# Maxima turned by single-pass matmuls, key tiles added on GpSimd ahead of the sums, value tile in any bank, new orders

**Profile.** The page is one execution under the profiler, slowest core; times in us unless marked ns, Lnnn a source line. Parts: engine busy times, 40 slices in busy tenths (PEclk is TensorE's granted clock), DMA queues, the critical chain, the costliest instruction groups (busy, mean ns, idle before and its releaser), DMA issues.

```text
span 1170.9 us, 25598 instructions
## 1 busy us (share of the span) xinstructions
PE 1096.0 (94%) x9212; PEld 844.8 (72%) x9212; DVE 724.0 (62%) x1787; ACT 648.8 (55%) x1399; POOL 213.4 (18%) x320
## 2 busy tenths in 40 slices
PE   6999999999999999999999968979799998999998
PEld 4778887777766767667665535868688876778887
DVE  3767767677577666775889843443374546846342
ACT  2444445554655654654677635634347686596853
POOL 0102202100000000101211140040240006413233
PEclk8999999999999999999999857988989999899999
DMA  8500000000000000000000004667864521000000
GB/s 298 144 2 1 11 10 10 11 1 12 10 2 1 20 1 2 19 2 1 11 11 11 17 30 148 208 198 223 289 225 145 195 77 33 17 1 11 11 1 20
DMA packets 43179, 71.42 MB, mean 61 GB/s; under 512 B 6768, under 2 KB 30384, under 8 KB 42800
## 3 DMA queue, kind: packets, MB, share of 16 engines
q1 hardware_dynamic: 41008, 65.59, 17.5%
q0 software_dynamic: 2048, 4.20, 1.1%
HBM read 60.39 MB, written 9.18 MB: 59 GB/s over the span
## 4 chain that ended last, share of the span: by engine, by line
PE 73%; DMA 6%; DVE 6%; issue 5%; ACT 5%; SPq 2%; another core or an unknown queue 2%; POOL 1%; POOLq 0%; ACTq 0%; DVEq 0%
PE bank L1255 5%; PE bank L1386 5%; PE bank L1159 5%; PE bank L966 4%; PE bank L916 4%; PE bank L900 4%; PE bank L955 4%; DMA stream_sb<-in_experts 3%; PE bank L1124 3%; PE bank L1143 3%; PE bank L1103 3%; PE bank L1265 3%; PE bank L1009 3%; PE bank L914 2%; PE bank L981 2%
## 5 line engine op out<-in xcount | busy, mean ns | idle before, releaser
L1982 DVE TENSOR_REDUCE nm_sb<-bank 128x1 f32<-128x512 f32 x256 | 161.8, 683 | 47.9 <-PE bank L1124 39.1
L1586 ACT ACTIVATE pb_sb<-bank 128x512 f32<-128x512 f32 x256 | 138.8, 600 | 82.2 <-PE bank L1143 69.8
L1255 PE MATMUL bank<-xgT_sb,stream_sb 128*128 128x128 f32 x736 | 104.0, 294 | 6.9 <-issue 5.1
L2103 DVE SCALAR_TENSOR_TENSOR hb_sb<-bank,stream_sb,gl_sb 128x128 f32<-128x128 f32 x184 | 55.1, 345 | 87.7 <-ACT gl_sb L1634 73.5
L2251 POOL TENSOR_SCALAR rt_sb<-mv_sb 128x2 f32<-128x2 f32 (+1 forms) x64 | 12.8, 200 | 529.2 <-DVE mv_sb L1921 172.9
L1255 PEld LDWEIGHTS bank<-xgT_sb,stream_sb 128*128 128x128 f32 x736 | 95.5, 207 | 12.1 <-issue 8.9
L1817 DVE TENSOR_REDUCE raw_sb<-bank 128x2 f32<-128x512 f32 x128 | 81.2, 685 | 25.1 <-PE bank L927 24.8
L1634 ACT ACTIVATE gl_sb<-bank,stream_sb 128x128 f32<-128x128 f32 x184 | 56.7, 365 | 71.6 <-PE bank L1255 51.5
L1471 ACT ACTIVATE pb_sb<-bank 128x512 f32<-128x512 f32 x128 | 67.9, 598 | 48.9 <-PE bank L955 48.4
L1386 PE MATMUL bank<-fw_sb,hb_sb 128*128 128x128 f32 x576 | 77.5, 278 | 0.1
L1386 PEld LDWEIGHTS bank<-fw_sb,hb_sb 128*128 128x128 f32 x576 | 73.7, 193 | 5.0 <-issue 0.3
(11 more groups left out here) (324 smaller groups left out, 2511.8 us busy)
## 6 DMA issues: line engine op xcount, KB each, us to landing
stream_sb<-in_experts SPq DMA_DIRECT2D x46, 772.0 KB
ctxT_sb<-in_ctxT SPq DMA_DIRECT2D x16, 256.0 KB, 2.7
slots_in<-on_sb SPq DMA_DIRECT2D x2, 1472.0 KB, 9.9
xg_sb<-slots_in SPq DMA_DIRECT2D x46, 64.0 KB
slots_out<-yt_sb SPq DMA_DIRECT2D x46, 64.0 KB
fw_sb<-in_fw SPq DMA_DIRECT2D x6, 384.0 KB
ctxN_sb<-in_ctxN SPq DMA_DIRECT2D x8, 256.0 KB, 2.8
x_sb<-in_x SPq DMA_DIRECT2D x8, 128.0 KB, 5.7
```

Source lines behind the costliest of these rows:

```text
L1255: m = mm(dst[:, (2 * k + i) * P:(2 * k + i + 1) * P], stream[:, a % NW, at + f * P:at + (f + 1) * P], xgT[:, a % NW, :], start=(k == i == ...
L1586: f(pb2[:, n % 3, c, :], tile(("B.st", u, m_, c))[:, :], ACT.Exp, scale=SC2).then_inc(S["B_p"], 1)
L1982: v.tensor_reduce(nm[:, u % 2, n % 2, at:at + 1], tile(("B.score", u, n, c))[:, :], AX.X, ALU.max, negate=True).then_inc(S["B_mx"], 1)
```

**Old kernel.**

| | before |
|---|---|
| median of 3 runs (lowest to highest) | 1174.21 us (1166.0 to 1182.94) |
| the profiled execution: time; span | 1172.67 us; 1170.9 us |
| busy TensorE matmul | 1096.0 us (94%) |
| busy VectorE, ScalarE, GpSimd | 724.0, 648.8, 213.4 us |
| chain that ended last, TensorE | 73% |

**Computes.**

```python
q = split(norm(x) @ Wq) * 64 ** -0.5          # 16 heads of 64
k, v = split(ctx @ Wkv)                       # 256 keys, and a null key
attn = softmax(q @ k.T, axis=-1)              # maxima over the keys, sums of the exponentials
out = layernorm((attn @ v) @ Wout)            # x = x + out
```

**Change tried.** The maxima are written as fp32r, and a matmul against an fp32r identity turns them to rows in place of a transpose of fp32. GpSimd adds the two key tiles of the exponentials of each pair of heads into a new buffer `ps0`, and `A.sum` runs four matmuls over the result in place of eight over the exponentials. The value tile of attention 2 takes a PSUM bank when it starts, in place of a fixed bank. The score matmuls of attentions 2 and 3 read all 32 or 64 rows of their slot, not 24, 25, 49 or 50. The buffers `hi` and `lo` of attention 1 go from five to four. The planner has the new steps and other weights, so all orders and banks differ.

```diff
-RQ = 5
+RQ = 4
-LOAD = {"PE": 2.2, "ACT": 2, "DVE": 0.8, "POOL": 2.4, "SP": 1.0}
+LOAD = {"PE": 2.5, "ACT": 2, "DVE": 0.8, "POOL": 2.5, "SP": 1.0}
...
-PULL, SWITCH, TURN = 0.02, 0.5, 0.15
+PULL, SWITCH, TURN = 0.017, 0.5, 0.15
...
-            put(("A.turn", u), PE, 0.45, ("A.min", u), tiles=[(("A.turn", u), ("A.mT", u))])
+            put(("A.turn", u), PE, 0.2, ("A.min", u), tiles=[(("A.turn", u), ("A.mT", u))])
...
+                put(("A.ps", u, q), PO, 1.3, ("A.exp", u, q, 1), ("A.sum", (n - 2) // 2))
-            put(("A.sum", u), PE, 0.89, ("A.val", u), ("A.rr", b - 1 if g == 0 else -1), ("S.third",))
+            put(("A.sum", u), PE, 0.45, ("A.val", u), ("A.ps", u, 1), ("A.rr", b - 1 if g == 0 else -1), ("S.third",))
...
+                    tiles=[(("B.val", 2 * b + s // 2), ("B.oe", 2 * b + s // 2))] if s % 2 == 0 and m == 1 else ())
...
-    holder[SUM_BANK], holder[O2_BANK] = ("A.rr", B - 1), ("B.oe", 2 * B - 1)
+    holder[SUM_BANK], holder[O2_BANK] = ("A.rr", B - 1), ("P.scale",)
...
-        nm = sb("nm", [P, 2, TT, GH])
+        nm = sb("nm", [P, 2, TT, GH], F32R)
+            ps0 = sb("ps0", [P, 2, 2, T], F32, part)
-            nmS = sb("nmS", [P, 2, TT, P], F32, part)
+            nmS = sb("nmS", [P, 2, TT, P], F32R, part)
...
                 for i in range(TT):
-                    m = pe.transpose(dst[:, i * P:(i + 1) * P], nmS[:, b % 2, i, :], ident[:, :])
+                    m = mm(dst[:, i * P:(i + 1) * P], nmS[:, b % 2, i, :], identr[:, :], start=(i == 0), stop=True,
+                           skip_group_check=True)
...
-                for j in range(TT):
-                    for h in range(GH):
-                        at = 32 * QUAD[h]
-                        m = mm(SUM[at:at + 32, :], w["esum"][:, g * 32:(g + 1) * 32],
-                               pb0[:, (2 * u + h // 2) % 3, h % 2, j * T:(j + 1) * T],
-                               start=(g == j == 0), stop=(g == 3 and j == 1), skip_group_check=True)
+                pe.wait_ge(S["L_xb"], 2 * u + 2)
+                for h in range(GH):
+                    at = 32 * QUAD[h]
+                    m = mm(SUM[at:at + 32, :], w["esum"][:, g * 32:(g + 1) * 32], ps0[:, h // 2, h % 2, :],
+                           start=(g == 0), stop=(g == 3), skip_group_check=True)
...
-                    m = mm(dst[c][:, :], q2[at:at + ROW2, u % 3, i * P:(i + 1) * P], k2[at:at + ROW2, u % 3, :],
+                    m = mm(dst[c][:, :], q2[at:at + SLOT2, u % 3, i * P:(i + 1) * P], k2[at:at + SLOT2, u % 3, :],
...
-                    m = pe.transpose(dst[0:GH, i * P:(i + 1) * P], nm[:, u % 2, i, :], ident[:, :])
+                    m = mm(dst[0:GH, i * P:(i + 1) * P], nm[:, u % 2, i, :], identr[:, :], start=(i == 0), stop=True,
+                           skip_group_check=True)
...
-                if u >= 2 and s % 2 == h == 0:
-                    pe.wait_ge(S["T_oe"], u // 2)
+                dst = fresh(("B.val", u // 2)) if s % 2 == h == 0 else tile(("B.val", u // 2))
...
+            def a_ps(u, q):
+                n = 2 * u + q
+                pool.wait_ge(S["A_p"], 2 * n + 2)
+                if n >= 2:
+                    pool.wait_ge(S["A_pv"], (n - 2) // 2 + 1)
+                pb = pb0[:, n % 3, :, :].rearrange("p c (j t) -> p c j t", j=TT)
+                g.tensor_tensor(ps0[:, q, :, :], pb[:, :, 0, :], pb[:, :, 1, :], ALU.add).then_inc(S["L_xb"], 1)
```

More of the change, by code:

```diff
@@ new lines @@
+PULL, SWITCH, TURN = 0.017, 0.5, 0.15
+EARLIER = {"A.apply": -2, "A.exp": -18, "A.fin": -9, "A.hi": 18.5, "A.lo": -5, "A.mT": -101.5, "A.max": -6,
+           "A.min": -11.5, "A.nneg": 6, "A.null": 3.5, "A.nulp": 0.5, "A.oT": 18, "A.out": -4, "A.pn": -3,
+           "A.proj": 4.5, "A.ps": -20.5, "A.rm": -4.5, "A.rr": 7, "A.rs": 58, "A.score": -1, "A.sel": -2.5,
+           "A.stat": -22, "A.sum": 2, "A.turn": 3, "A.val": -0.5, "A.value": 6.5, "A.vout": -71.5, "A.xT": 71.5,
+           "A.xb": -66, "A.yrs": -51.5, "A.ysb": 14, "A.yst": -6.5, "B.exp": 1, "B.fin": 5.5, "B.hi": 5.5,
+           "B.lo": -1, "B.mTr": -2, "B.max": -1.5, "B.oe": -36, "B.on": 8.5, "B.ont": 3.5, "B.proj": 1.5, "B.qk": -9,
+           "B.st": -5.5, "B.take": -0.5, "B.tb": 5, "B.tn": 6.5, "B.turn": -0.5, "B.val": 1, "B.y": 11,
+           "C.L1": -22.5, "C.L1f": -2.5, "C.apply": 5.5, "C.ext": -68.5, "C.ka": 9, "C.kr": 1.5, "C.l1x": -11.5,
+           "C.lb": -5.5, "C.lt": -91.5, "C.rs": -34, "C.sh": 14.5, "C.stat": 1.5, "C.th": -43.5, "C.v2": -2.5,
+           "C.v2e": -7.5, "C.x2": 12.5, "C.xT": 0.5, "C.xb": 45.5, "C.xf": -4, "C.xk": -35.5, "C.xp": 9.5,
+           "D.bd": -3, "D.bds": -108.5, "D.dep": -4, "D.deps": -17, "D.eq": -8, "D.gsel": -5.5, "D.hps": -2.5,
+           "D.pb": -35, "D.pd": -1.5, "D.pdb": 7, "D.rp": -135, "D.ss": 22, "F.acc": -25, "F.h": 39, "F.in": -33.5,
+           "F.out": 10, "F.ty": -11, "F.wh": 48.5, "F.wl": -72, "F.xh": 0.5, "F.xl": -81, "G.add": 25, "G.get": 41.5,
+           "L.exp": 11, "L.fin": 38.5, "L.hi": -17.5, "L.lo": -22.5, "L.mTr": -33.5, "L.max": 3.5, "L.oe": 21,
+           "L.on": -84.5, "L.ont": -1, "L.proj": 6.5, "L.st": -6.5, "L.take": 9, "L.tb": 1.5, "L.tm": 28,
+           "L.tn": -42.5, "L.turn": 8.5, "L.val": -13, "L.y": 8.5, "M.gl": 23.5, "M.h": -5, "M.in": -7, "M.out": 8,
+           "N.apply": 56.5, "N.rs": -42, "N.stat": -73.5, "N.tr": 6, "N.v3": -17.5, "N.vt": -25.5, "N.xT": -1.5,
+           "N.xb": -55.5, "P.bias": -258, "P.casts": 47, "P.comb": -11.5, "P.copy": -41.5, "P.null": 55.5,
+           "P.scale": -69.5, "P.sums": 13, "R.acc": -19, "R.apply": 6, "R.bias": 22.5, "R.dl": -163.5, "R.ex": 4.5,
+           "R.gt": 6.5, "R.gts": 13.5, "R.lg": 8.5, "R.pos": 1, "R.put": 29, "R.rank": -114.5, "R.rs": 23.5,
+           "R.slot": 87, "R.stat": -11, "R.tr": 2, "R.xT": 4, "S.bias": 138.5, "S.brow": 92.5, "S.ctxN": 80.5,
+           "S.ctxT": 122, "S.fill": 119.5, "S.first": 133, "S.fourth": 48, "S.last": 133.5, "S.later": 52,
+           "S.lrow": 152, "S.mask": 128, "S.out": -63, "S.second": 69, "S.store": 122, "S.third": 118, "S.tile": 124,
+           "X.tr": 10, "X.xT": 5, "Y.out": 2, "late": 67.5}
@@ L248, in attention2 @@
                 put(("B.max", u, n, c), DV, 0.61, ("B.score", u, n), ("B.turn", u - 2))
-        put(("B.turn", u), PE, 0.45, ("B.max", u, 3, 1), tiles=[(("B.turn", u), ("B.mTr", u))])
+        put(("B.turn", u), PE, 0.2, ("B.max", u, 3, 1), tiles=[(("B.turn", u), ("B.mTr", u))])
         put(("B.mTr", u), AC, 0.3, ("B.turn", u), ("S.brow", u - 1))
@@ L257, in attention2 @@
             if m % 2:
-                put(("B.val", u, m // 2), PE, 0.9, ("B.exp", u, m, 1), ("C.v2e", b), ("C.ext", b), ("P.scale",), ("B.oe", 2 * b + s // 2 - 1 if s % 2 == 0 else -1))
+                put(("B.val", u, m // 2), PE, 0.9, ("B.exp", u, m, 1), ("C.v2e", b), ("C.ext", b), ("P.scale",),
+                    tiles=[(("B.val", 2 * b + s // 2), ("B.oe", 2 * b + s // 2))] if s % 2 == 0 and m == 1 else ())
         if s % 2:
@@ L341, in attention3 @@
                 put(("L.max", u, q, c), DV, 0.61, ("L.score", u, q), ("L.turn", u - 2))
-        put(("L.turn", u), PE, 0.45, ("L.max", u, 1, 1), tiles=[(("L.turn", u), ("L.mTr", u))])
+        put(("L.turn", u), PE, 0.2, ("L.max", u, 1, 1), tiles=[(("L.turn", u), ("L.mTr", u))])
         put(("L.mTr", u), AC, 0.28, ("L.turn", u), ("S.lrow", u - 1))
@@ L412, in signal_of @@
     k, i = step[0], step[1:]
+    if k == "P.scale":
+        return "pre_dve", 11
     u = i[0]
@@ L728, in program @@
         bank = [ctx.enter_context(nc.psum_tensor(f"bank{i}", [P, 512], F32)) for i in range(8)]
-        SUM, O2 = bank[SUM_BANK][:, 0:T], bank[O2_BANK][:, 0:T]
+        SUM = bank[SUM_BANK][:, 0:T]
         def tile(key):
@@ L934, in a_turn @@
                 pe.wait_ge(S["A_nm"], u + 1)
+                if u == 0:
+                    pe.wait_ge(S["pre_act"], 1)
                 for i in range(TT):
-                    m = pe.transpose(dst[:, i * P:(i + 1) * P], nmS[:, b % 2, i, :], ident[:, :])
+                    m = mm(dst[:, i * P:(i + 1) * P], nmS[:, b % 2, i, :], identr[:, :], start=(i == 0), stop=True,
+                           skip_group_check=True)
                 m.then_inc(S["A_mt"], 1)
@@ L1142, in b_exp @@
                         at = SLOT2 * (2 * (m_ % 2) + c)
-                        m = mm(dst[c][:, j * T:(j + 1) * T], k2[at:at + ROW2 + 1, u % 3, key], q2[at:at + ROW2 + 1, u % 3, :],
+                        m = mm(dst[c][:, j * T:(j + 1) * T], k2[at:at + SLOT2, u % 3, key], q2[at:at + SLOT2, u % 3, :],
                                start=(j == 0), stop=(j == 1), skip_group_check=True)
@@ L1154, in b_val @@
                     pe.wait_ge(S["C_ext"], b + 1)
-                if u >= 2 and s % 2 == h == 0:
-                    pe.wait_ge(S["T_oe"], u // 2)
+                dst = fresh(("B.val", u // 2)) if s % 2 == h == 0 else tile(("B.val", u // 2))
                 for j in range(2):
                     for c in range(GH):
```

(20 more changed lines are left out.)

**Estimate beforehand.** The prediction took TensorE to bound the kernel from 30 to 650 us. From 1174 us it took 25 for lighter work, added 4 for GpSimd's adds and took 3 for orders and bank: 1150 us, between 1130 and 1172.

**After the run.** Change in run time: -2.8%.

The changed kernel takes 1144.05 us (median of 10 runs, 1133.83 to 1153.2) against 1175.12 us before (10 runs): ratio 0.9719, 95% interval 0.9673 to 0.9765, so 2.8% faster (31 us by the two medians). The ratios here are of fast executions alone; two of the changed kernel's ten fell in a slower state. The profiled execution has a span of 1144.2 us against 1170.9.

A forecast was written before the change was run, and what follows sets the result against it.

The forecast's parts named there:

- 25 us for work taken off TensorE: From 30 to 650 us: 16 us from attention 1's sums, 7 us from turns in attentions 1 and 2, 2 in attention 3.
- 4 us lost to the adds on GpSimd: 64 adds, 82 us on GpSimd, may hold up its token-chain steps and keep probability tiles longer: 4 us off the gain.
- nothing for the full rows: Score matmuls reading 32 rows instead of 24 stream no fewer columns, so no change in time.
- I give them 3 us: New orders and free bank: little before 650 us; 3 us gained after it, where TensorE idles up to 15 of 100.
- TensorE's 98% of busy time: From 30 to 650 us TensorE, busy 98 of every 100 us at full clock, bounds the kernel; VectorE, about 71, has room.
- booked at 9 us: Turns 0.11 us less than 0.22 a pair: 7 us over attentions 1 and 2, 2 us more in attention 3.
- what leaves TensorE there leaves the time, unless a new wait replaces it: From 30 to 650 us, TensorE work removed shortens the kernel, barring a new wait; the basis of the 25 us.
- the 16 booked: Attention 1's sums: eight matmuls instead of 16 in the chain's 1.00 us, 0.50 us less, 32 times: 16 us.
- The sums never waited for the adds: Attention 1: the last add lies under the value matmuls, 1.88 us, so the sum waits little.

**Why the prediction was right in its number and wrong in its reason.**

The prediction was 1150 us (1130 to 1172) from 1174; measured were 1144.05 us from 1175.12. It booked 25 us for work taken off TensorE, 4 us lost to the adds on GpSimd, 3 us for new orders and the free bank, and nothing for the full rows. Its number came out by luck: the terms that it booked brought almost nothing, and those that it set near zero brought the gain.

**The main cause is the new order of the work, with its banks and buffers, not the lighter work.** With every step's instructions put back as before, and only the new order, banks and buffer count kept, the kernel took 1148.9 us, ratio 0.982 (0.976 to 0.988): some 21 us (14 to 28). Its mean granted clock was that of the kernel before, 0.955, so the clock is not the reason. Which of order, free bank and buffer count carries the 21 us was not separated. With the new steps planned under the old weights the kernel took 1173.0 us, ratio 1.002: attention 1 ended 14 us earlier than before, attention 2 24 us later. The order is a rare find: with a single planner number put back from 0.017 to 0.02 the kernel took 1216.8 us, ratio 1.043, and the new weights in the kernel before gave 1206.9 us, ratio 1.031. The step of the prediction that failed is "I give them 3 us". It read TensorE's 98% of busy time as no room for an order to win. Yet from 46 to 546 us, at the same 495 us of busy time, the new order got through 4507 matmul instructions where the old one did 4405. The room lay at least in part in short waits that count as busy: starts of TensorE more than 0.3 us apart, on different lines, took 63 us in place of 72.

**The 25 us of the sums and turns did not arrive.** With both put back as before and the new order kept, the kernel took 1137.2 us, ratio 0.9745 (0.969 to 0.980), which can't be told from the changed kernel's 0.9719.

The turns were booked at 9 us because eight single-pass matmuls of 256 columns take 0.45 us. They did not halve. All 80, counted from their starts, took 24.8 us before and 24.7 in the changed kernel. In attention 1 the two instructions of a turn start 0.14 us apart in place of 0.11, which fits the loading of the maxima as weights, 189 ns in place of 141. In attention 2 the shortest turn passes in 0.12 us in place of 0.22, but half take 0.30 or more. The estimate went by columns streamed and left the loading out.

The sums did shrink, by 13 us of the 16 booked. Here the step that failed is "what leaves TensorE there leaves the time, unless a new wait replaces it". With light sums and without GpSimd's adds (the second key tile left out of the sums), attention 1 ended at 533 us, with the heavy sums at 545, with light sums and adds at 546: the adds took back the 12 us. And of the 12 us without the adds, 2 were left at the end of attention 2, where the granted clock was 0.86 in place of 0.92. That kernel took 1136.4 us, ratio 0.970 (0.966 to 0.974), near the 0.973 of the heavy sums, and over four executions of each the granted clock was 0.959 against 0.969. So a lower clock replaced the work, where the prediction looked for a wait; that it is the cause was not tested.

**The cost of the adds was under-sized and of another kind.** Booked were 4 us for a held-up GpSimd queue and probability tiles kept longer; 12 us is what the stage showed. The sums never waited for the adds, as the prediction said (0.0 us idle before them). It was VectorE that waited: a step from SBUF that began during an add ended only with it, 0.93 us in place of 0.18 in one case, and TensorE waited 8 us for VectorE in place of 3. VectorE's steps from PSUM were not held. The Trainium skill, "GPSIMD Engine Reference", section "Key points", says that GpSimd shares its SBUF interfaces with VectorE, with contention when a VectorE instruction is in a two-port mode or has two SBUF inputs. This trace agrees for steps with two SBUF inputs, such as the one of 0.93 us. Normalisations and casts, with one tensor each, were held too; that they ran in a two-port mode no run shows.

**Full rows were not nothing.** Alone in the kernel before they gave 1166.7 us, ratio 0.9945 (0.991 to 0.998), with nearly the same busy time but a mean granted clock of 0.962 in place of 0.955. The prediction asked only how many columns are streamed. Order and rows together, 0.982 times 0.9945, make 0.977; the two measured together gave 0.9745 and the whole change 0.9719, which is within the intervals.

**What to carry to other kernels.**

When a change alters both the work and a planned order, hold the plan and put the work back before crediting either; a sum of durations that comes out right proves nothing. A stage with TensorE busy 98% may still have 2% in it for a better order, and a neighbour of the found order was 7% slower than it, so time every new plan after any edit, however small. Size a shortened step from all its instances and not from one pair in the chain. Before work goes from a full engine to an idle one, look for instructions of a third engine that the idle one holds up.

**What the runs showed of the hardware.**

- Turning the maxima by fp32r matmuls against an identity in place of fp32 transposes saved nothing over 80 turns (24.7 us against 24.8). With 128 columns as weights the two instructions of a turn started 0.14 us apart (0.11 with transposes), the weight load taking 189 ns (141); with 4 columns a pair took 0.12 us at best (0.22).
- A GpSimd add of 128x512 fp32 from SBUF (1291 ns) held VectorE steps on SBUF that began after it, until it ended: `A.min` 0.93 us in place of 0.18, seven normalisations 669 to 1320 ns in place of 340, each of these seven ending 0.08 us after the add. Steps that met no GpSimd step kept their time, and so did reductions from PSUM (683 ns).
- Score matmuls on 32 and 64 rows in place of 24 to 50 were nearly as long one by one (490 and 502 ns busy in one group), yet the kernel was 0.55% (0.2 to 0.9) faster, with a mean granted clock of 0.962 in place of 0.955.
- Less TensorE work went with a lower granted clock. Under the new order with full rows its mean over the executions behind the ratios was 0.969 in both kernels with the heavy sums, and 0.959, 0.960 and 0.966 in the three with light ones.
